# Joint Exp and Ln tables, another order on ScalarE, id masks in the norm's factor and all softplus sums on VectorE

## The chip, the cores and the metric

One core of one Trainium2 chip runs the kernel. The metric is the device time of one execution in microseconds (us), the median of three runs. Engines are called as in the profile: TensorE is PE (its weight load PEld), VectorE is DVE, ScalarE is ACT, GpSimd is POOL, SyncE is SP. TensorE's clock has two levels, 2.4 GHz and 1.2 GHz; the profile gives the granted share, 1.00 or 0.50.

## The reference, cut to what matters

2048 token ids (16 sequences of 128) pick rows of a 256-wide embedding (an id outside the vocabulary gives a zero row). On these rows runs a selective state-space block, then a layer of experts.

```python
h = one_hot(x) @ embedding                      # [16, 128, 256]
u = layernorm(h)                                # residual of the block
xn = (u - mean(u)) * rsqrt(var(u) + eps) * ln_w + ln_b
xc, z = split(xn @ W_in.T)                      # 512 channels each
xconv = silu(conv_b + causal_conv(xc, 4 taps))
dt, B, C = split(xconv @ W_xproj.T, [16, 32])
dt = softplus(dt @ W_dt.T + b_dt)
# 16 states for each of 512 channels, scanned over 128 positions
hs = scan(exp(dt * -exp(A_log)), dt * B * xconv)
y = (sum_n(hs * C) + xconv * Dskip) * silu(z)
h = h + y @ W_out.T + u
h = h + experts(layernorm(h))                   # 8 experts, two for each token
```

## The kernel before

The program has three stages. The **front** computes all that is not a scan, for four groups of four sequences (512 tokens; `GT` = 4 sequences, `NG` = 4 groups, `ND` = 4 tiles of 128 channels). The **scan loop** goes through 4 x 16 x 4 tiles of 128 channels by 512 tokens. The **expert stage** sorts tokens by expert and runs 39 tiles. The change touches only the front and the loop's first waits.

Each engine has its own program, written out by hand, and the engines meet by semaphores: `wait_ge` holds an engine in its order, `then_inc` counts up when an instruction is done. There is no planner. All matrices are fp32, and one product of 128 rows by 512 columns stands as two instructions in the trace.

**SyncE** loads `ids`, then five tensors (`first_in`: the input norm's weights, `W_in`, the convolution), then seven (`weights_in`), then stores C of each group as it comes (L339) and starts the loop's loads.

**GpSimd** sends four indirect gathers for each group (`emb_in[g]`), and computes for each group powers of the variance (`roots`: the factor of both norms in one, `rstd1_ready`, and the factor that restores the residual, `rstd_ready`). Its order is gather 0, gather 1, roots 0, gather 2, roots 1, gather 3, roots 2, roots 3. Then come the softplus sums `add_up`: softplus(v) is taken as relu(v) + ln(1 + e) + a correction, with e = exp(-|v|) and the correction e - ((e + 1) - 1). GpSimd adds the last two and the first for groups 0 to 2 and one tile of group 3, 512 wide, and VectorE the remaining three tiles.

**VectorE**: statistics of a group (`statistics_in`), norms (`norms_in`), residual (`residual_in`), three taps of the convolution for four tiles (`convs`, L877), `corrections`; at the end `first_dtu`, `first_dtuT` and its share of the sums; then it clears six columns (`columns_clear`), on which ScalarE's first decay waits.

**TensorE**, the order for each group g: four x products (`inputs`, banks 0 to 3; the fourth also waits for `proj_ready` of the group before, whose bank it takes), `steps(g-1)` (turns B, then dt from a projection with 16 rows), four z products, `turn_rows(g+1)`, `project(g)`.

**ScalarE**: id masks of 128x256 (L575), copies of the turned norm with weight and bias (`turned`, L581), `conv_start` (L588), `step_in` (|v| and relu(v), L616 and L617), `conv_out` (Silu, L593), `gate_of` (Silu, L597), `project_out` (L603), `b_out` (L607), `log_table` (a one-element Ln, L621), `step_log` (Exp over 128x2048 at L625, Ln at L629), the Exp of `a_sb` (L668). An activation function needs its table set loaded; the build puts a load of a set ahead of the first activation that the loaded set does not serve. In groups 1 to 3 `log_table`, `step_log` and then `project_out(g)` stand behind the gates. The decays of the loop are at L699, its weighting with B at L693.

Of the kernel before, what the change touches and what calls it, by code (L numbers as in the profile page):

```python
# [39 lines left out]
def tower_kernel(nc, ids, emb_w, ln_w, ln_b, w_in, conv_w, conv_b, w_xp, w_dt, b_dt, a_log, d_skip,  # L40
# [30 lines left out]
    LAST_ADDS = 1  # L71
    DT_POOL, DT_DVE = (NG - 1) * ND + LAST_ADDS, ND - LAST_ADDS
# [27 lines left out]
    with ctx:  # L100
# [56 lines left out]
        def carve(*shape):  # L157
# [121 lines left out]
            corr_ready dt_ready dt2_ready  # L279
# [35 lines left out]
        def _(sp):  # L315
# [17 lines left out]
            for dst, src in first:  # L333
                sp.dma_start(dst, src, allow_slow_non_contiguous=True).then_inc(s["first_in"], 16)
            for dst, src in loads:
                sp.dma_start(dst, src, allow_slow_non_contiguous=True).then_inc(s["weights_in"], 16)
# [83 lines left out]
        def _(pool):  # L420
# [28 lines left out]
            def roots(g):  # L449
                pool.wait_ge(s["stats_ready"], g + 1)  # L450
                nc.gpsimd.tensor_tensor(rstd_in[:, g, :, :], spread_in[:, g, :, :], power[:, :, :],
                                        ALU.pow).then_inc(s["rstd1_ready"], 1)
                chain.then(nc.gpsimd.tensor_tensor(back_in[:, g, :], spread_in[:, g, 1, :], half_power[:, :], ALU.pow))
                chain.settle()
                pool.wait_ge(s["rstd1_ready"], g + 1)
                nc.gpsimd.tensor_tensor(back_in[:, g, :], back_in[:, g, :], rstd_in[:, g, 0, :],
                                        ALU.mult).then_inc(s["rstd_ready"], 1)

# [4 lines left out]
            def add_up(g, quarters):  # L463
                pool.wait_ge(s["ln_ready"], g + 1)
                pool.wait_ge(s["corr_ready"], g + 1)
                for d in quarters:
                    chain.then(nc.gpsimd.tensor_tensor(sp_l[:, d, :], sp_l[:, d, :], sp_t[:, d, :], ALU.add))
                chain.settle()
                for d in quarters:
                    nc.gpsimd.tensor_tensor(dt_sb[:, g, d, :], dt_sb[:, g, d, :], sp_l[:, d, :],  # L470
                                            ALU.add).then_inc(s["dt_ready"], 1)

            gather(0)
            gather(1)
            roots(0)
            gather(2)
            roots(1)
            gather(3)
            roots(2)
            roots(3)  # L480
            for g in range(NG - 1):
                add_up(g, range(ND))
            add_up(NG - 1, range(LAST_ADDS))


# [77 lines left out]
        def _(act):  # L563
# [7 lines left out]
            def mask(g):  # L571
                act.wait_ge(emb_in[g], 16 * GT)
                act.wait_ge(s["ok_ready"], 1)
                for i in range(g * GT, g * GT + GT):
                    nc.scalar.activation(h_res[:, i, :], h_res[:, i, :], ACT.Copy,  # L575
                                         scale=id_ok[:, i:i + 1]).then_inc(s["masked"], 1)

# [42 lines left out]
            def log_table():  # L620
                nc.scalar.activation(warm[:, :], ident[:, 0:1], ACT.Ln, bias=1.0).then_inc(s["warmed"], 1)  # L621

            def step_log(g):
                chain.settle()
                nc.scalar.activation(sp_e, sp_e, ACT.Exp, scale=-1.0).then_inc(s["exp_ready"], 1)  # L625
                act.wait_ge(s["exp_ready"], g + 1)
                if g > 0:
                    act.wait_ge(s["dt_ready"], g * ND)
                nc.scalar.activation(sp_l, sp_e, ACT.Ln, bias=1.0).then_inc(s["ln_ready"], 1)  # L629

            mask(0)
            mask(1)
# [4 lines left out]
            mask(2)  # L637
            mask(3)
            for d in range(ND):
                conv_out(0, d)  # L640
            for d in range(ND - 1):
                gate_of(0, d)
            turned(1)
            gate_of(0, ND - 1)
            project_out(0)
            act.wait_ge(s["weights_in"], 16 * LOADS)
            for g in range(1, NG):
# [3 lines left out]
                step_in(g - 1, 0)  # L651
                step_in(g - 1, 1)
                conv_out(g, 0)
                conv_out(g, 1)
                step_in(g - 1, 2)
                step_in(g - 1, 3)
                conv_out(g, 2)
                conv_out(g, 3)
                for d in range(ND - 1):
                    gate_of(g, d)  # L660
                if g + 1 < NG:
                    turned(g + 1)
# [897 lines left out]
```

## Time and profile before

| | |
|---|---|
| median of three runs | 847.37 us (847.04 to 848.75) |
| the profiled execution: its time, its span | 852.11 us, 850.3 us |
| busy share: TensorE, VectorE, ScalarE, GpSimd | 87%, 63%, 67%, 57% |
| mean granted clock of TensorE | 0.940 |
| start to the first decay (front) | 157.21 us |
| busy in the first 160 us: PE, DVE, ACT, POOL | 118.17, 85.10, 107.72, 65.07 us |
| chain that ended last, whole span | PE 62%, ACT 23%, DVE 6%, POOL 3%, issue 3% |
| table loads of ScalarE in the front | 17 of 1283 ns |

The span is cut by what runs in it: the front to 157.21, the scan loop to about 500, lists and the expert tiles to the end. Engines' busy shares are means over all three. The chain is followed back from the last instruction; in the front it passes from engine to engine, so its order in time says more than its shares.

### The profile page before, as it was taken

To read this page: it belongs to the slowest core of one execution; us is meant where nothing else is said; L and a number is where in the kernel's file an instruction comes from. 1 tells how busy PE (TensorE), PEld (TensorE's weight loads), DVE (VectorE), ACT (ScalarE), POOL (GpSimd) and SP (SyncE) were. 2 spreads that over 40 slices of the span, in tenths; PEclk is the share of its full clock that TensorE was granted. 3 is DMA by queue.
4 is the path that set the end of the run, shared out by engine and by line. 5 is a ranking of instruction groups with operands and counts; after the bars stand their busy time and mean duration, and the time that the engine had idled before them with its cause. 6 is when DMAs were issued, how large, how long until landed. Compare 5 with 4: busy or idle time off the path is not lost.

```text
span 850.3 us, 14854 instructions
## 1 busy us (share of the span) xinstructions
PE 740.2 (87%) x4834; PEld 627.1 (74%) x4835; DVE 532.4 (63%) x875; ACT 571.4 (67%) x859; POOL 488.0 (57%) x303
## 2 busy tenths in 40 slices
PE   0998995589889998999899982799999999999994
PEld 0443433468678987898789872789999999999993
DVE  3765246899899989998999957723333333333331
ACT  2667787899999999999999911154444444444430
POOL 7424045699999999999999940023333333333332
PEclk9997886599999999999999996699999999999998
DMA  6200001012121124312431505237322222222221
GB/s 135 47 3 2 0 3 39 13 50 61 40 62 51 51 88 154 105 52 88 150 104 51 194 1 198 15 93 218 82 34 35 34 36 37 37 37 37 37 31 19
DMA packets 45677, 53.65 MB, mean 63 GB/s; under 512 B 15376, under 2 KB 33168, under 8 KB 45504
## 3 DMA queue, kind: packets, MB, share of 16 engines
q1 hardware_dynamic: 37376, 40.74, 16.0%
q0 software_dynamic: 8256, 12.33, 8.8%
q8 instruction: 26, 0.43, 0.2%
q14 instruction: 19, 0.16, 0.1%
HBM read 43.61 MB, written 9.44 MB: 62 GB/s over the span
## 4 chain that ended last, share of the span: by engine, by line
PE 62%; ACT 23%; DVE 6%; POOL 3%; issue 3%; DMA 1%; POOLq 0%; DVEq 0%; ACTq 0%
PE bank L1231 48%; ACT arena L693 9%; ACT arena L699 9%; PE bank L1314 6%; PE bank L1326 5%; POOL h_res L445 1%; DMA h_res<-in_embedding,id_u 1%; PE bank L1490 1%; DVE arena L957 1%; ACT arena L625 1%; PE bank L1335 1%; DVE hT L957 1%; POOL rows_sb L493 0%; ACT arena L684 0%; DVE arena L945 0%
## 5 line engine op out<-in xcount | busy, mean ns | idle before, releaser
L957 DVE TENSOR_TENSOR_SCAN arena<-arena,bank 128x512 f32<-128x512 f32 x170 | 199.0, 1205 | 9.5 <-POOL g_own L493 2.5
L693 ACT ACTIVATE arena<-arena 128x512 f32<-128x512 f32 x256 | 181.6, 712 | 4.9 <-PE bank L1314 4.0
L1314 PE MATMUL bank<-ident,arena 128*128 128x128 f32 x1024 | 160.0, 280 | 28.4 <-ACT arena L693 18.5
L699 ACT ACTIVATE arena<-arena 128x508 f32<-128x508 f32 x256 | 180.4, 707 | 0.0
L541 POOL DMA_INDIRECT out<-rows_sb,to_u x39 | 61.9, 1587 | 174.3 <-DVE from_u L1146 87.4
L1314 PEld LDWEIGHTS bank<-ident,arena 128*128 128x128 f32 x1024 | 120.6, 144 | 51.6 <-ACT arena L693 23.9
L1231 PEld LDWEIGHTS bank<-xT,arena 128*128 128x128 f32 x1248 | 147.7, 195 | 4.7 <-ACT hT L794 1.9
L1231 PE MATMUL bank<-xT,arena 128*128 128x128 f32 x1248 | 148.2, 278 | 2.2 <-ACT xT L781 2.2
L493 POOL TENSOR_TENSOR rows_sb<-hT,c_bc 128x1024 f32<-128x1024 f32 x43 | 102.0, 2373 | 10.0 <-DVE hT L957 8.3
L957 DVE TENSOR_TENSOR_SCAN hT<-arena,bank 128x512 f32<-128x512 f32 x86 | 101.2, 1204 | 7.3 <-PE bank L1314 2.5
L493 POOL TENSOR_TENSOR g_own<-arena,c_bc 128x1024 f32<-128x1024 f32 x43 | 102.1, 2375 | 5.0 <-DVE arena L957 3.4
L493 POOL TENSOR_TENSOR arena<-arena,c_bc 128x1024 f32<-128x1024 f32 x42 | 99.8, 2375 | 5.1 <-DVE arena L957 2.7
L1153 DVE TENSOR_TENSOR bank<-bank,b1T 128x512 f32<-128x512 f32 x78 | 54.6, 700 | 73.1 <-PE bank L1231 73.1
L786 ACT ACTIVATE arena<-arena 128x2048 f32 x39 | 74.5, 1910 | 34.6 <-SPq L414 26.4
L1165 DVE TENSOR_TENSOR rows_sb<-bank,h_res 128x256 f32<-128x256 f32 x39 | 16.6, 425 | 104.7 <-PE bank L1231 104.7
L1231 PE MATMUL bank<-arena,hT 128*128 x320 | 72.5, 380 | 1.1 <-DVE rows_sb L1167 1.1
L1231 PE MATMUL bank<-hT,arena 128*128 128x512 f32 x128 | 67.9, 690 | 5.5 <-ACT rows_sb L603 4.5
L794 ACT ACTIVATE hT<-bank 128x512 f32<-128x512 f32 x40 | 23.9, 597 | 72.4 <-DVE bank L1153 72.4
L529 POOL DMA_INDIRECT rows_sb<-expert_in,from_u x39 | 38.7, 992 | 57.0 <-DVE from_u L1146 45.8
L1231 PE MATMUL bank<-arena 128*128 128x256 f32 (+2 forms) x224 | 61.0, 401 | 10.8 <-DVE arena L1134 10.2
L794 ACT ACTIVATE hact<-bank 128x512 f32<-128x512 f32 x38 | 22.7, 597 | 70.2 <-DVE bank L1153 70.2
L1231 PE MATMUL bank<-arena,hact 128*128 x304 | 68.8, 380 | 0.0
(197 smaller groups left out, 1060.0 us busy)
## 6 DMA issues: line engine op xcount, KB each, us to landing
c_bc<-c_rows SPq DMA_DIRECT2D x64, 256.0 KB, 3.2
arena<-in_w SPq DMA_DIRECT2D x16, 1024.0 KB, 6.8
expert_in<-hact SPq DMA_DIRECT2D x4, 512.0 KB, 4.4
out<-h_res SPq DMA_DIRECT2D x4, 512.0 KB, 5.3
arena<-in_w_in SPq DMA_DIRECT2D x1, 1024.0 KB, 5.2
h_res<-in_b SPq DMA_DIRECT2D x1, 1024.0 KB, 9.5
rows_sb<-expert_in,from_u POOLq DMA_INDIRECT x39, 2.9
out<-rows_sb,to_u POOLq DMA_INDIRECT x39, 3.8
```

What stands on the lines that cost most here:

```text
L493: nc.gpsimd.tensor_tensor(g_pair[u // 2 % 3], h_pair[u // 2 % 3], bc(c_bc[:, q % CSL, :], 1, 2, GW), ALU.mult).then_inc(s["g_ready"], 2)
L529: nc.gpsimd.indirect_dma_start(out=xt[:, k, :], out_offset=None, in_=x2_dram, in_offset=bass.IndirectOffsetOnAxis(ap=from_u[k][:, :], axis ...
L541: nc.gpsimd.indirect_dma_start(out=sum_dram, out_offset=bass.IndirectOffsetOnAxis(ap=to_u[k][:, :], axis=0), in_=yt[:, k, :], in_offset=No ...
L693: nc.scalar.activation(wT[:, q % WSL, j, :], dtuT[:, j, :], ACT.Copy, scale=bT[:, j, q:q + 1]).then_inc(s["wT_ready"], 1)
L699: nc.scalar.activation(seqs(decay[u % ASL])[:, :, 1:L], seqs(dt_sb[:, g, d, :])[:, :, 1:L], ACT.Exp, scale=a_sb[:, d, n:n + 1]).then_inc(s ...
L786: nc.scalar.activation(w1_now[:, k, :, :], w1_sb[:, bass.ds(e, 1), :, :].rearrange("p a k h -> p (a k) h"), ACT.Copy).then_inc(s["w1_moved ...
L794: nc.scalar.activation(hid[k][:, bass.ts(b, BANK)], up_ps[b][:, :], ACT.Gelu_apprx_tanh).then_inc(s["hid_ready"], 1)
L957: nc.vector.tensor_tensor_scan(h_buf[u % HSL], decay[u % ASL], dbt_ps[u % DSL][:, :], 0.0, ALU.mult, ALU.add).then_inc(s["scan_ready"], 1)
L1153: nc.vector.tensor_tensor(up_ps[b][:, :].rearrange("p (k t) -> p k t", t=P), up_ps[b][:, :].rearrange("p (k t) -> p k t", t=P), b1T[:, bas ...
L1231: return nc.tensor.matmul(dst, lhsT, rhs, start=first, stop=last)
L1314: ins = nc.tensor.transpose(dbt_ps[u % DSL][:, bass.ts(j, P)], wT[:, q % WSL, j, bass.ts(d, P)], ident[:, :])
L1326: ins = nc.tensor.matmul(y_ps[d][:, bass.ts(j, P)], g_buf[u % GSL][:, bass.ts(j, P)], ident[:, :], start=(n == 0 and j == 0), stop=(n == N ...
```

## The change

- ScalarE loads the set `natural_log_exp_and_others` by name ahead of each group's Exp (`step_exp`); `log_table` is gone, and Ln (`step_log`) is a step of its own. In groups 1 and 2 the order is now: step_in of all four tiles, conv_out of all four, step_exp, turned, step_log, gates, project_out. In group 3 the gates come ahead of step_exp, and project_out ahead of step_log.
- The id masks leave ScalarE. `roots` multiplies the factor of both norms by `id_ok`, so the normed rows are zero for a bad id; GpSimd then masks the four rows of the residual in one 128x1024 product (`mask`), behind the norms and ahead of `residual_in`.
- GpSimd's order is gather 0, 1, roots 0, mask 0, gather 2, 3, roots 1, mask 1, roots 2, mask 2, roots 3, mask 3. It has no softplus sums.
- VectorE waits for the gathered rows directly, takes statistics of the next group ahead of the residual of this one, and does both sums of each group 2048 wide (`add_up`). `first_dtu` moves ahead of `corrections(2)`.
- SyncE issues the seven later loads when group 0's rows are in.

The waits on `dt_ready` count one per group instead of one per tile.

```diff
@@ -68,8 +68,6 @@
...
     Y_LAG = 4
-    LAST_ADDS = 1
-    DT_POOL, DT_DVE = (NG - 1) * ND + LAST_ADDS, ND - LAST_ADDS
     FIRST_LOADS, LOADS = 5, 7
...
@@ -332,6 +330,7 @@
...
         sp.dma_start(dst, src, allow_slow_non_contiguous=True).then_inc(s["first_in"], 16)
+    sp.wait_ge(emb_in[0], 16 * GT)
     for dst, src in loads:
...
@@ -448,39 +447,38 @@
...
         pool.wait_ge(s["stats_ready"], g + 1)
-        nc.gpsimd.tensor_tensor(rstd_in[:, g, :, :], spread_in[:, g, :, :], power[:, :, :],
-                                ALU.pow).then_inc(s["rstd1_ready"], 1)
+        chain.then(nc.gpsimd.tensor_tensor(rstd_in[:, g, 1, :], spread_in[:, g, 1, :], power[:, 0, :], ALU.pow))
+        chain.settle()
+        nc.gpsimd.tensor_tensor(rstd_in[:, g, 1, :], rstd_in[:, g, 1, :], id_ok[:, bass.ts(g, GT)],
+                                ALU.mult).then_inc(s["rstd1_ready"], 1)
+        chain.then(nc.gpsimd.tensor_tensor(rstd_in[:, g, 0, :], spread_in[:, g, 0, :], power[:, 0, :], ALU.pow))
         chain.then(nc.gpsimd.tensor_tensor(back_in[:, g, :], spread_in[:, g, 1, :], half_power[:, :], ALU.pow))
         chain.settle()
-        pool.wait_ge(s["rstd1_ready"], g + 1)
         nc.gpsimd.tensor_tensor(back_in[:, g, :], back_in[:, g, :], rstd_in[:, g, 0, :],
...
+    def mask(g):
+        pool.wait_ge(s["xn_ready"], g * GT + GT)
+        nc.gpsimd.tensor_tensor(h_res[:, bass.ts(g, GT), :], h_res[:, bass.ts(g, GT), :],
+                                bc(id_ok[:, bass.ts(g, GT)], 2, GT, C), ALU.mult).then_inc(s["masked"], 1)
     def past():
...
         pool.sem_inc(s["pool_turns"], 1)
-    def add_up(g, quarters):
-        pool.wait_ge(s["ln_ready"], g + 1)
-        pool.wait_ge(s["corr_ready"], g + 1)
-        for d in quarters:
-            chain.then(nc.gpsimd.tensor_tensor(sp_l[:, d, :], sp_l[:, d, :], sp_t[:, d, :], ALU.add))
-        chain.settle()
-        for d in quarters:
-            nc.gpsimd.tensor_tensor(dt_sb[:, g, d, :], dt_sb[:, g, d, :], sp_l[:, d, :],
-                                    ALU.add).then_inc(s["dt_ready"], 1)
...
     gather(1)
+    pool.wait_ge(s["ok_ready"], 1)
     roots(0)
+    mask(0)
     gather(2)
+    gather(3)
     roots(1)
-    gather(3)
+    mask(1)
     roots(2)
+    mask(2)
     roots(3)
-    for g in range(NG - 1):
-        add_up(g, range(ND))
-    add_up(NG - 1, range(LAST_ADDS))
+    mask(3)
...
@@ -568,13 +566,6 @@
...
-    def mask(g):
-        act.wait_ge(emb_in[g], 16 * GT)
-        act.wait_ge(s["ok_ready"], 1)
-        for i in range(g * GT, g * GT + GT):
-            nc.scalar.activation(h_res[:, i, :], h_res[:, i, :], ACT.Copy,
-                                 scale=id_ok[:, i:i + 1]).then_inc(s["masked"], 1)
     def turned(g):
...
@@ -617,59 +608,55 @@
...
-    def log_table():
-        nc.scalar.activation(warm[:, :], ident[:, 0:1], ACT.Ln, bias=1.0).then_inc(s["warmed"], 1)
-    def step_log(g):
+    def step_exp(g):
+        nc.scalar.preload_act_table_set("natural_log_exp_and_others")
         chain.settle()
         nc.scalar.activation(sp_e, sp_e, ACT.Exp, scale=-1.0).then_inc(s["exp_ready"], 1)
+    def step_log(g):
         act.wait_ge(s["exp_ready"], g + 1)
         if g > 0:
-            act.wait_ge(s["dt_ready"], g * ND)
+            act.wait_ge(s["dt_ready"], g)
         nc.scalar.activation(sp_l, sp_e, ACT.Ln, bias=1.0).then_inc(s["ln_ready"], 1)
-    mask(0)
-    mask(1)
     act.wait_ge(s["first_in"], 16 * FIRST_LOADS)
...
         conv_start(0, d)
-    mask(2)
-    mask(3)
     for d in range(ND):
         conv_out(0, d)
-    for d in range(ND - 1):
+    turned(1)
+    for d in range(ND):
         gate_of(0, d)
-    turned(1)
-    gate_of(0, ND - 1)
     project_out(0)
...
         b_out(g - 1)
-        step_in(g - 1, 0)
-        step_in(g - 1, 1)
-        conv_out(g, 0)
-        conv_out(g, 1)
-        step_in(g - 1, 2)
-        step_in(g - 1, 3)
-        conv_out(g, 2)
-        conv_out(g, 3)
-        for d in range(ND - 1):
+        for d in range(ND):
+            step_in(g - 1, d)
+        for d in range(ND):
+            conv_out(g, d)
+        if g + 1 < NG:
+            step_exp(g - 1)
+            turned(g + 1)
+            step_log(g - 1)
+            if g == 1:
+                act.wait_ge(s["a_bounded"], 1)
+                nc.scalar.activation(a_sb, a_sb, ACT.Exp).then_inc(s["a_exp"], 1)
+        for d in range(ND):
             gate_of(g, d)
         if g + 1 < NG:
-            turned(g + 1)
-        gate_of(g, ND - 1)
-        log_table()
-        step_log(g - 1)
-        if g == 1:
-            act.wait_ge(s["a_bounded"], 1)
-            nc.scalar.activation(a_sb, a_sb, ACT.Exp).then_inc(s["a_exp"], 1)
-        project_out(g)
+            project_out(g)
+        else:
+            step_exp(g - 1)
+            project_out(g)
+            step_log(g - 1)
     b_out(NG - 1)
...
         step_in(NG - 1, d)
+    step_exp(NG - 1)
     step_log(NG - 1)
...
@@ -723,8 +710,7 @@
...
         with_b(w)
-    act.wait_ge(s["dt_ready"], DT_POOL)
-    act.wait_ge(s["dt2_ready"], DT_DVE)
+    act.wait_ge(s["dt_ready"], NG)
     for u in range(DECAY_LEAD // 2):
...
@@ -836,8 +822,8 @@
...
     def statistics_in(g):
+        dve.wait_ge(emb_in[g], 16 * GT)
         for j in range(GT):
-            dve.wait_ge(s["masked"], g * GT + j + 1)
             chain.then(nc.vector.bn_stats(st[:, j, :], h_res[:, g * GT + j, :]))
...
@@ -859,7 +845,7 @@
...
         dve.wait_ge(s["rstd_ready"], g + 1)
-        dve.wait_ge(s["xn_ready"], g * GT + GT)
+        dve.wait_ge(s["masked"], g + 1)
         for j in range(GT):
...
@@ -906,15 +892,22 @@
...
+    def add_up(g):
+        dve.wait_ge(s["ln_ready"], g + 1)
+        dve.wait_ge(s["corr_ready"], g + 1)
+        chain.then(nc.vector.tensor_tensor(sp_l, sp_l, sp_t, ALU.add))
+        chain.settle()
+        nc.vector.tensor_tensor(dt_sb[:, g, :, :], dt_sb[:, g, :, :], sp_l, ALU.add).then_inc(s["dt_ready"], 1)
     statistics_in(0)
     norms_in(0)
+    statistics_in(1)
     residual_in(0)
-    statistics_in(1)
     dve.wait_ge(s["first_in"], 16 * FIRST_LOADS)
...
     norms_in(1)
+    statistics_in(2)
     residual_in(1)
-    statistics_in(2)
     dve.wait_ge(s["weights_in"], 16 * LOADS)
...
@@ -922,30 +915,25 @@
...
     norms_in(2)
+    statistics_in(3)
     residual_in(2)
-    statistics_in(3)
     corrections(0)
+    add_up(0)
     dve.wait_ge(s["a_exp"], 1)
...
     corrections(1)
+    add_up(1)
     convs(3)
+    first_dtu()
     corrections(2)
-    first_dtu()
+    add_up(2)
     first_dtuT()
-    corrections(NG - 1)
-    dve.wait_ge(s["ln_ready"], NG)
-    dve.wait_ge(s["corr_ready"], NG)
-    rest = slice(LAST_ADDS, ND)
-    chain.then(nc.vector.tensor_tensor(sp_l[:, rest, :], sp_l[:, rest, :], sp_t[:, rest, :], ALU.add))
-    chain.settle()
-    for d in range(LAST_ADDS, ND):
-        nc.vector.tensor_tensor(dt_sb[:, NG - 1, d, :], dt_sb[:, NG - 1, d, :], sp_l[:, d, :],
-                                ALU.add).then_inc(s["dt2_ready"], 1)
-    dve.wait_ge(s["dt_ready"], DT_POOL)
-    dve.wait_ge(s["dt2_ready"], DT_DVE)
+    corrections(3)
+    add_up(3)
+    dve.wait_ge(s["dt_ready"], NG)
     for k in range(ASL):
...
```

## Rows read from the trace of the kernel before

**Rows 1.** Chain of waits, front: start us, length us, what
```profile
7.30 5.11 DMA h_res<-in_embedding,id_u
...
15.43 1.68 POOL rstd_in L451
...
30.76 3.70 DMA h_res<-in_embedding,id_u
...
65.62 1.28 ACT L621
...
155.92 1.28 ACT L699
```

**Rows 2.** TensorE in order of time: start, length, line, operands, [idle before <-releaser]
```profile
21.66 16.73 PE L1231 MATMUL bank<-hT,arena 128*128 128x512 f32 x32 [1.05 <-ACT hT L581]
...
39.83 3.67 PE L1231 MATMUL bank<-arena 128*128 128x512 f32 x8 [0.57 <-ACT arena L593]
43.34 7.03 PE L1231 MATMUL bank<-hT,arena 128*128 128x512 f32 x16
...
50.73 3.70 PE L1231 MATMUL bank<-rows_sb,arena 16*128 16x512 f32 x8
54.36 8.83 PE L1231 MATMUL bank<-hT,arena 128*128 128x512 f32 x16
...
67.34 5.31 PE L1231 MATMUL bank<-hT,arena 128*128 128x512 f32 x12
75.66 3.78 PE L1231 MATMUL bank<-hT,arena 128*128 128x512 f32 x4 [3.01 <-ACT rows_sb L603]
...
80.23 7.19 PE L1231 MATMUL bank<-rows_sb,arena 16*128 16x512 f32 x8
...
100.96 5.31 PE L1231 MATMUL bank<-hT,arena 128*128 128x512 f32 x12
107.72 1.99 PE L1231 MATMUL bank<-hT,arena 128*128 128x512 f32 x4 [1.45 <-ACT rows_sb L603]
...
110.07 4.78 PE L1231 MATMUL bank<-rows_sb,arena 16*128 16x512 f32 x8
```

**Rows 3.** Stretches: length, busy of each engine, clock; the last DVE alone
```profile
54.00:58.00 4.00, 4.00 (x7) 1.58 (x6) 3.86 (x10) 4.00 (x8) 0.00 (x0) 0.57 0.02 4
76.00:92.00 16.00, 16.00 (x22) 6.29 (x22) 11.23 (x20) 11.52 (x19) 7.95 (x7) 0.50 0.01 2
...
43.34:67.34 24.00, 13.34 (x30) 0.93 0.01 2
```

**Rows 4.** ScalarE in order of time, the same columns
```profile
3.19 1.28 ACT L575 ACT_TABLE_LOAD   x1 [3.04 <-DVE id_ok L829]
...
20.09 1.42 ACT L581 ACTIVATE hT<-bank,arena 128x512 f32<-128x512 f32 x2
...
57.50 1.20 ACT L593 ACTIVATE arena<-arena 128x512 f32<-128x512 f32 x2
...
68.43 1.91 ACT L625 ACTIVATE arena<-arena 128x2048 f32<-128x2048 f32 x1
...
75.03 0.58 ACT L603 ACTIVATE rows_sb<-bank 128x512 f32<-128x512 f32 x1
...
124.21 0.60 ACT L597 ACTIVATE arena<-bank 128x512 f32<-128x512 f32 x1 [1.12 <-PE bank L1231]
```

**Rows 5.** Groups by line and shape, front: count | busy us, mean ns
```profile
L894 DVE TENSOR_TENSOR arena<-arena 128x2048 f32<-128x2048 f32 x4 | 9.2, 2292 | 0.1
...
L901 DVE TENSOR_TENSOR arena<-arena 128x512 f32<-128x512 f32 x4 | 5.7, 1483 | 0.0
...
L892 DVE TENSOR_SCALAR arena<-arena 128x2048 f32<-128x2048 f32 x4 | 4.9, 1227 | 38.9 <-ACT arena L625 22.6 <-issue 16.3
...
L453 POOL TENSOR_TENSOR back_in<-spread_in,half_power 128x4 f32<-128x4 f32 x4 | 4.2, 1042 | 0.0
```

**Rows 6.** The page's groups: GpSimd's broadcast product in the loop
```profile
L493 POOL TENSOR_TENSOR rows_sb<-hT,c_bc 128x1024 f32<-128x1024 f32 x43 | 102.0, 2373 | 10.0 <-DVE hT L957 8.3
```

More of the change, by code:

```diff
@@ L278, in tower_kernel @@
             xconv_ready z_done zgate_ready projected proj_ready c_stored steps_done step_read exp_ready ln_ready
-            corr_ready dt_ready dt2_ready
+            corr_ready dt_ready
             b_turned bT_ready dtu_turned dtuT_ready wT_ready dbt_ready
@@ L890, in corrections @@
                 if g > 0:
-                    dve.wait_ge(s["dt_ready"], g * ND)
+                    dve.wait_ge(s["dt_ready"], g)
                 chain.then(nc.vector.tensor_scalar(sp_t, sp_e, 1.0, -1.0, ALU.add, ALU.add))
@@ L898, in first_dtu @@
                 dve.wait_ge(s["xconv_ready"], NG * ND)
-                dve.wait_ge(s["dt_ready"], ND)
+                dve.wait_ge(s["dt_ready"], 1)
                 for d in range(ND):
```

## The prediction

> **What bounds the kernel now.** The table of stretches comes first: the front, from the first instruction to the first decay, takes 157.21 us of the 850.3 us span; behind it lie the scan loop and the expert tiles, which no line of the diff touches. So the question is only how early the front ends. The chain of waits says what it is made of [rows 1]: a gather (5.11 us at the start, while other loads ran; 3.70 us when it was alone), long runs of TensorE, and table loads of ScalarE of 1.28 us each (one ahead of `Ln`, one at 142.86, one at 155.92 right ahead of the first decays). Then TensorE in order of time [rows 2]: from 21.66 to 72.6 it hardly stops. Group 1's x half starts at 43.34 and group 2's at 67.34, a period of 24.0. The next, 67.34 to 100.96, takes 33.6. In it TensorE stands 3.01 us for ScalarE's copy L603 (`project_out(1)`), which frees the bank of the fourth x product. After that stop the clock is granted at 0.50, the lower of its two levels (1.2 of 2.4 GHz), from 76 to 92 [rows 3], and the time-step products take 7.19 where the same eight took 3.70 in group 1. Last, ScalarE in order of time [rows 4] shows why L603 is late: it stands behind `log_table` and `step_log`, that is behind three table loads, an `Exp` and a `Ln` of 1.91 each, and one load more for `a_sb`. From the end of the last z product at 124.21 (the gate starts there) to the first decay at 157.21 is a tail of 33.0 in which ScalarE, VectorE, TensorE and ScalarE again take turns.
>
> So: TensorE sets the front while it is fed, ScalarE's order makes it stop, and at the end the softplus chain sets it. Everything below is measured against these times of the profiled execution (852.11 us; the median of the three runs is 847.37, so I take the gain off the median unscaled).
>
> **Part 1, start to the first x product (gain 1.4).** The seven late loads are now issued when group 0's gather has landed. The gather's last instruction goes out at 7.30; it landed 5.11 later (12.41) beside these loads, and 3.70 is what it took alone [rows 1]. I take 11.0; the other end is 12.41, no gain. Statistics start on it at once instead of behind four masks: they end about 2.1 later (13.1), GpSimd is free of gather(1) at 13.24. The first factor is now one pow of 4 columns, 1.04 (L453) and a small product, some 0.25, instead of one of 8 columns that let VectorE go at 17.11 [rows 5]. Norms start at 14.8 instead of 17.14. TensorE's turning starts as the norms end, 1.5 later, 16.35; the first half of it is out 1.1 later, 17.45. Now a price that the diff does not show: ScalarE's first activation is `turned(0)`, and the first one carries the table load. Where does a load stand? At L575 the program waits for the gather and then for `id_ok`; the load went at 3.19, released by `id_ok`, nine us before the gather was in [rows 4]. So a load stands behind the wait that is written last. For `turned(0)` that is the turned rows: 1.28 lands on the path. Then two copies as now (1.42) and 0.15: the first x product starts at 20.3 instead of 21.66. Gain 1.4; between 0 and 1.4 by the gather.
>
> The loads moved behind the gather are seven issues of about 0.5 on SyncE and land some 10 us after 11.0; the first user waits at about 39, so 15 us cover them. gather(2) and gather(3) now stand behind `mask(0)` on GpSimd: a 128x1024 product, 2.37 by the nearest row (L493) [rows 6]. GpSimd: roots(0) to 17.2, mask to 19.6, eight gathers of 1.25 to 29.9, roots(1) first result 31.3; `norms_in(1)` asks at 35.2. Cover 3.9. Masks 1 to 3 run beside VectorE's statistics and only hold `residual_in`, with 2 us or more to spare each.
>
> **Part 2, group 0 (gain 0.57).** The Silus no longer stand behind masks 2 and 3, so TensorE's 0.57 wait at 39.83 goes [rows 2]; its work up to there is the same.
>
> **Part 3, groups 1 to 3 (gain 13.0).** After `conv_out` ScalarE now loads the joint set once (1.28), does `Exp`, `turned`, `Ln` (the set serves both), loads Silu's set once and gates. In old times: conv_out(1) ends 58.7, Exp 61.9, turned(2) when TensorE has turned, 63.7 to 65.1, Ln 67.0, a_sb 67.2, load 68.5, four gates 70.7, `project_out(1)` ends 71.2 instead of 75.6. The fourth x product is due at 72.6: no stop. What is late next is VectorE: Ln ends 67.0, two 2048-wide sums of 2.29 each (by L894, the same shape) end 71.6, then convs(2) from 71.9, just as their bank copies start; they end at 80.4, and conv_out(2) behind step_in is due at the same time. Its Exp and `turned(3)` then have 2 us to spare. So TensorE sets the period: group 2 takes 24.0 like group 1 instead of 33.6, gain 9.6. Group 3, x start to last z: 19.85 as in group 1 (43.34 to 63.19) [rows 2] instead of 23.25 (100.96 to 124.21), gain 3.4. Sum 13.0. The last z ends at 124.2 - 1.4 - 0.57 - 13.0 = 109.2; call it T.
>
> The clock in this: in group 1 it was granted at 0.57 from 54 to 58, after products whose stationary side has 16 rows and with no stop before them, then 1.00 again [rows 3]; that stays in the 24.0. The Trainium skill ("TensorE: Matmul & The Clock Gate", Part 1) says that whatever is issued in the first busy stretch after an idle one runs at the lower clock. By it, too, taking the stop away keeps groups 2 and 3 like group 1.
>
> **Part 4, the tail (33.0 becomes 23.7, gain 9.3).** T: last gate 0.6, joint load 1.28, Exp 1.91: T+3.8. project_out(3) now follows here, T+4.4 (it waited for Ln at T+9.1 before); Ln T+6.3. VectorE: first_dtu lies between T and T+3.8 (four sums of 512: 0.57 each scaled from L894, up to 1.48, the L901 row beside a busy GpSimd [rows 5]; 2.3 to 5.9, so up to 2.1 late); corrections(2) 1.23 + 2.29: T+7.4. That frees step_in(3): eight activations of 0.58, T+12.0. Then the named load is issued again though the set is in: 1.28 or nothing; I count it. Exp T+15.2; corrections(3) T+18.8; two sums 4.6, T+23.4; memsets 0.3: T+23.7. The first decay finds `Exp` in the loaded set, so the 1.28 at 155.92 is gone. TensorE's steps(3) have to end by T+10.9: they start at T+4.4 after a stop of 0.8 only; at full clock 0.9 + 3.70, at half 1.1 + 7.19, which costs up to 1.9 [rows 2].
>
> First decay: 109.2 + 23.7 = 132.9 instead of 157.21, gain 24.3. 847.37 - 24.3 = **823.1 us**.
>
> How loads count: 17 become 8, but they are not worth 9 x 1.28, since most lay beside TensorE. A row puts a load's price at 1.28 with the next activation right behind. The Trainium skill ("ScalarE: Activation LUTs", What ACT_TABLE_LOAD costs) gives about 2.66 for a switch, a drain with it; the trace does not show that second part, and by it the three loads gone from the tail would be worth 8.0 instead of 3.8.
>
> **Rivals.**
> (a) The clock falls in groups 2 and 3 as before although the stop is gone. For it: eight products at 4.78 in group 3 after a stop of only 1.45 [rows 2]. Against: group 1. Price: group 2 steps 7.19 for 3.70 and z by its rows some 0.6 more, 4.1; group 3 1.1 + 0.6; tail 1.9. 7.7: 830.8.
> (b) VectorE becomes the bound. Its old work per group is 13.34 busy [rows 3], corrections add 1.23 + 2.29 and the sums 4.6: 21.4 against 24.0. Were all of it 17% dearer beside other engines, 25.0 a group (two groups) and the tail 1.2: +3.2, 826.3. For it: convs(2) start within 0.1 of their input.
> (c) Slower. The masks on GpSimd repeat one scalar along the inner dimension, a form that no row shows. All of norms and residuals wait for them in order. With m us each, the lateness is (m - 6.3) + (m - 4.5) + (m - 4.7) + (m - 6) once all are positive; it eats 24.3 at m = 11.5, five times the 2.37 row; at m = 12 the time is 849. Against: L493 repeats an operand as well. The Trainium skill ("GPSIMD Engine Reference", Specifications) says that GpSimd and VectorE share interfaces when VectorE reads two SBUF inputs; L901 at 1.48 each agrees, but the masks run beside statistics, and the sums leave GpSimd.
> (d) The loads are not saved: the joint set is not kept for `Ln` or for the decays. Then 1.28 in each tail step: +3.8, 826.9.
>
> **How the numbers follow.** Forecast 0.63, (a) 0.15, (b) 0.11, (c) 0.03, (d) 0.05, within 0.2% for reasons unseen 0.03. The forecast's own range: low end the second named load free (1.3) and each group's lower clock shorter (1.8 in all), 820.0; high end no gain from the gather, 1.4, and first_dtu or steps(3) late, 2.1, 826.6. The range to be held takes in (a), (b) and (d): 819.5 to 831. A measurement tells 0.2% (1.7 us) from no change. Faster 0.94, same 0.03, slower 0.03.
>
> **What would show it.** L603 of group 1 ends before TensorE's fourth x product is due and no stop of TensorE above 1 us stands between 25 and 110; x starts 24 apart; a load of ScalarE between the first turning and `turned(0)`; no load ahead of the first decays at about 133; the clock at 1.00 in each group but for some 4 us. Wrong if gaps ahead of GpSimd's masks or VectorE's residuals appear on the chain, if the period of groups 2 and 3 is above 26, or if the loop behind the front got longer.

## The result, and the profile after

The changed kernel takes **827.42 us** (median of 4 runs, 826.68 to 827.84); the kernel before, run beside it, 847.76 us (847.04 to 848.75). The ratio is 0.975 (95% interval 0.973 to 0.977): 20.3 us less. The forecast was 823.1 us, 24.3 less; it named the side and the places, and took about 4 us too much off. The measured time lies above the forecast's own high end (826.6) and inside the range to be held only by the room that was left there for the rivals.

The profiled execution of after took 827.62 us with a span of 825.9 us. Its first decay, which ends the front, is at 133.67 us (forecast 132.9; before 157.21). Behind it lie 692.2 us, before 693.1: the loop and the experts kept their length within 0.9. So nearly all of the gain is in the front.

TensorE in order of time, the lines that answer to [rows 2] (start, length, line, operands, idle before and its releaser):

```profile
20.64 16.89 PE L1219 MATMUL bank<-hT,arena 128*128 128x512 f32 x32 [2.12 <-ACT hT L572]
...
41.69 7.03 PE L1219 MATMUL bank<-hT,arena 128*128 128x512 f32 x16
...
65.69 7.03 PE L1219 MATMUL bank<-hT,arena 128*128 128x512 f32 x16
...
73.08 3.69 PE L1219 MATMUL bank<-rows_sb,arena 16*128 16x512 f32 x8
76.71 8.83 PE L1219 MATMUL bank<-hT,arena 128*128 128x512 f32 x16
...
89.68 7.03 PE L1219 MATMUL bank<-hT,arena 128*128 128x512 f32 x16
...
113.93 0.66 PE L1255 MATMUL bank<-ident,rows_sb 128*128 128x128 f32 x4 [0.96 <-ACT rows_sb L594]
```

The line 67.34 of before ran 12 instructions and stopped 3.01 for L603; here 16 run through from 65.69. From 20.64 to the end of `project(3)` no line has an idle time noted. x products start at 41.69, 65.69 and 89.68: 24.0 apart each time, as forecast. What is left of stops is 0.96 ahead of the last `steps`, where 5.70 stood.

ScalarE (the lines that answer to [rows 4]; L594 is the old L603, L612 the named load, L614 Exp, L620 Ln, L588 the gate, L686 the decay):

```profile
17.76 1.28 ACT L572 ACT_TABLE_LOAD   x1 [17.61 <-PE bank L1228]
19.05 1.45 ACT L572 ACTIVATE hT<-bank,arena 128x512 f32<-128x512 f32 x2
...
58.36 1.91 ACT L614 ACTIVATE arena<-arena 128x2048 f32<-128x2048 f32 x1
...
63.35 1.91 ACT L620 ACTIVATE arena<-arena 128x2048 f32<-128x2048 f32 x1
...
65.42 1.28 ACT L588 ACT_TABLE_LOAD   x1
...
68.64 0.63 ACT L594 ACTIVATE rows_sb<-bank 128x512 f32<-128x512 f32 x1
...
109.58 0.60 ACT L588 ACTIVATE arena<-bank 128x512 f32<-128x512 f32 x1 [1.12 <-PE bank L1219]
...
121.82 1.28 ACT L612 ACT_TABLE_LOAD   x1
...
133.67 1.33 ACT L686 ACTIVATE arena<-arena 128x508 f32<-128x508 f32 x2 [3.15 <-DVE arena L938]
```

`project_out(1)` is at 68.64 to 69.3; the fourth x product was due at 70.9. The first line is the price that the diff does not show: the first activation's load begins when the turned rows are there (17.61 idle, released by TensorE) and holds the copies to 19.05. The load at 121.82 is the second named one. The first decay has no load ahead of it.

TensorE's clock (stretch: length, busy, granted clock, DMA share, GB/s), to be held against [rows 3]:

```profile
52.00:56.00 4.00, 4.00 (x7) 0.73 0.02 4
56.00:76.00 20.00, 20.00 (x55) 0.97 0.01 2
76.00:80.00 4.00, 4.00 (x7) 0.72 0.00 0
```

After each run of 16-row products the clock falls for a part of the z products (0.73, 0.72) and comes back; the 16 us at 0.50 of before are gone.

### The profile page after: what moved, and what is told of

The parts are those of the page before. It is cut to its first block, busy times and chain, and to the rows that moved or that the text cites. A ratio compares the mean times of both kernels' runs of the same rounds, so it can differ in the third digit from the quotient of the medians.

```text
span 825.9 us, 14806 instructions
## 1 busy us (share of the span) xinstructions
PE 727.1 (88%) x4834; PEld 623.4 (75%) x4835; DVE 540.5 (65%) x879; ACT 551.8 (67%) x831; POOL 465.3 (56%) x289
## 4 chain that ended last, share of the span: by engine, by line
PE 66%; ACT 21%; DVE 7%; POOL 2%; issue 2%; DMA 1%; POOLq 0%; DVEq 0%; ACTq 0%
PE bank L1219 51%; ACT arena L680 9%; ACT arena L686 9%; PE bank L1302 7%; PE bank L1314 6%; PE bank L1478 1%; DVE arena L945 1%; POOL rows_sb L491 1%; POOL arena L507 1%; PE bank L1323 1%; DVE arena L880 1%; DMA h_res<-in_embedding,id_u 0%; ACT arena L614 0%; PE bank L1228 0%; DVE hT L945 0%
## 5 line engine op out<-in xcount | busy, mean ns | idle before, releaser
L1302 PE MATMUL bank<-ident,arena 128*128 128x128 f32 x1024 | 161.3, 282 | 27.8 <-ACT arena L680 19.4
L686 ACT ACTIVATE arena<-arena 128x508 f32<-128x508 f32 x256 | 180.0, 705 | 3.1 <-DVE arena L938 3.1
L1219 PE MATMUL bank<-hT,arena 128*128 128x512 f32 x128 | 64.5, 664 | 2.1 <-ACT hT L572 2.1
```

The costliest lines, as they stand in the source:

```text
L686: nc.scalar.activation(seqs(decay[u % ASL])[:, :, 1:L], seqs(dt_sb[:, g, d, :])[:, :, 1:L], ACT.Exp, scale=a_sb[:, d, n:n + 1]).then_inc(s ...
L1219: return nc.tensor.matmul(dst, lhsT, rhs, start=first, stop=last)
L1302: ins = nc.tensor.transpose(dbt_ps[u % DSL][:, bass.ts(j, P)], wT[:, q % WSL, j, bass.ts(d, P)], ident[:, :])
```

## The experiments

Ten runs follow. The changed kernel ran only beside the result; these ran in three sets on three chips, where the kernel before had medians of 846.64, 848.34 and 846.76. So a difference of about 1 us from the 827.42 of the changed kernel rests on the traces and not on the medians.

**before_again** and **before_third** are the kernel before, unchanged.

> The kernel before, unchanged, profiled once more. Open: the two profiled spans differ by 24.4 us (850.3 to 825.9), the medians by only 20.3; the profiled execution of before was 852.11 us, its other runs 847.0 to 848.8. Theory A (the front's length before is not one number: after TensorE's stop in group 2 the clock stays at 0.50 for a stretch that differs from run to run, 16 us in the profiled one): this profile shows a front about 4 us shorter than 157.2, with the difference between 75 and 97 us, and loop and experts as before. Theory B (the scan loop or the expert tiles of the profiled execution were slow): the front ends at 157 again and the stretches behind it are 4 us shorter than 693.1.

> The kernel before, unchanged, profiled a third time. The first profiled execution had its first decay at 157.2, the second at 147.0, with the same stops of TensorE (3.0, 1.5, 5.7 us) and different clocks behind them. Theory A: this one too has the three stops within 0.1 us of those, its first decay anywhere from 147 to 157, and the difference stands in the z products and the 16-row products of groups 1 to 3 (7.1 against 8.8 to 9.5, and 3.7 against 7.2). Rival: the stops themselves differ by us, and with them the front.

before_again took 841.08 us, its first decay at 147.04; before_third 848.65 us, 153.78. The other 33 runs of the kernel before lie between 839.36 and 852.72; the four of the changed kernel within 1.2 us. The same lines of before_again:

```profile
55.40 7.13 PE L1231 MATMUL bank<-hT,arena 128*128 128x512 f32 x16
...
66.67 5.31 PE L1231 MATMUL bank<-hT,arena 128*128 128x512 f32 x12
75.01 1.98 PE L1231 MATMUL bank<-hT,arena 128*128 128x512 f32 x4 [3.03 <-ACT rows_sb L603]
...
77.36 3.93 PE L1231 MATMUL bank<-rows_sb,arena 16*128 16x512 f32 x8
81.22 8.55 PE L1231 MATMUL bank<-hT,arena 128*128 128x512 f32 x16
...
93.92 5.31 PE L1231 MATMUL bank<-hT,arena 128*128 128x512 f32 x12
```

and of before_third:

```profile
67.19 5.31 PE L1231 MATMUL bank<-hT,arena 128*128 128x512 f32 x12
75.52 3.38 PE L1231 MATMUL bank<-hT,arena 128*128 128x512 f32 x4 [3.02 <-ACT rows_sb L603]
...
79.27 4.75 PE L1231 MATMUL bank<-rows_sb,arena 16*128 16x512 f32 x8
83.94 9.43 PE L1231 MATMUL bank<-hT,arena 128*128 128x512 f32 x16
...
97.52 5.31 PE L1231 MATMUL bank<-hT,arena 128*128 128x512 f32 x12
```

The stops are the same in all three (3.01, 3.03, 3.02 ahead of the fourth x product of group 2). What differs is how fast the work behind them runs: `steps(1)` took 7.19, 3.93 and 4.75, the z products of group 2 9.46, 8.55 and 9.43, those of group 1 8.83, 7.13 and 8.83. From 76 to 92 us the clock was granted at 0.50, 0.89 and 0.71:

```profile
76.00:92.00 16.00, 16.00 (x43) 7.39 (x42) 10.91 (x20) 13.41 (x23) 7.32 (x6) 0.89 0.00 1
```

```profile
76.00:92.00 16.00, 16.00 (x30) 6.36 (x30) 11.24 (x20) 11.96 (x21) 7.83 (x7) 0.71 0.01 2
```

So the front of before was 147 to 157 us long in three executions, and the clock makes the difference: the waits differ by little (before_again starts 0.9 later and waits 1.69 instead of 0.57 in group 0). Theory A holds, B falls (behind the first decay lie 693.1, 692.3 and 693.1 us). Cut at the same points, in us. The tail starts at the last gate, in before_again and before_third at the end of the last z product, at most 0.04 earlier.

| | to the first x product | group 0 | group 1 | group 2 | group 3 to its last z | tail | first decay |
|---|---|---|---|---|---|---|---|
| before, [rows 2, 4] | 21.66 | 21.68 | 24.00 | 33.62 | 23.25 | 33.00 | 157.21 |
| before_again | 22.60 | 21.77 | 22.30 | 27.25 | 20.08 | 33.04 | 147.04 |
| before_third | 21.61 | 21.58 | 24.00 | 30.33 | 23.22 | 33.04 | 153.78 |
| after | 20.64 | 21.05 | 24.00 | 23.99 | 19.90 | 24.09 | 133.67 |
| forecast | 20.3 | 21.1 | 24.0 | 24.0 | 19.85 | 23.7 | 132.9 |

**stop_back.** Does the stop bring the clock down?

```diff
+                if g == 1:
+                    for k in range(4):
+                        nc.scalar.activation(g_own[:, :, :], zgate[:, 0, 0:2, :], ACT.Copy).then_inc(s["warmed"], 1)
+                        act.wait_ge(s["warmed"], k + 1)
                 if g + 1 < NG:
                     project_out(g)
```

> The changed kernel with four idle copies of 128x1024 (some 1.1 us each) on ScalarE ahead of project_out(1), so that L603's answer comes about 3 us after the fourth x product of group 2 is due: TensorE's stop of before, alone, in the kernel that has no other. Forecast's pricing (stop 3.0 and, behind it, a clock at 0.50 for 16 us that costs 6.6 more, from the profiled execution of before): about 837 us. Theory A (the stop costs its 3 us always, the clock behind it falls in some executions and not in others): 829.5 to 831 us with a spread over the executions of several us, where the changed kernel's own are within 1.2. Rival (the stop has nothing to do with the clock): 830.4 us and no more spread than 1.2.

830.92 us (828.50 to 833.25 over 6 runs), ratio to before 0.981 (0.978 to 0.984). The profiled one, 832.97:

```profile
64.89 5.31 PE L1223 MATMUL bank<-hT,arena 128*128 128x512 f32 x12
72.87 3.65 PE L1223 MATMUL bank<-hT,arena 128*128 128x512 f32 x4 [2.67 <-ACT rows_sb L594]
...
76.89 4.47 PE L1223 MATMUL bank<-rows_sb,arena 16*128 16x512 f32 x8
81.30 9.71 PE L1223 MATMUL bank<-hT,arena 128*128 128x512 f32 x16
...
95.15 7.03 PE L1223 MATMUL bank<-hT,arena 128*128 128x512 f32 x16
```

The stop came out at 2.67. By the medians it costs 3.5, by the slowest run 5.8, by the fastest 1.1, and the runs spread over 4.8 us: within theory A's figures and far from the forecast's pricing (837). In this trace group 2 takes 30.26 (64.89 to 95.15) instead of 23.99: 2.67 of stop and 3.6 of slower work behind it. The fourth x product ran at 3.65 instead of 1.98, `steps(1)` at 4.47 instead of 3.69. Four traces now have a stop of about 3 us at this place. Behind it the fourth x product took 3.78, 3.38 and 3.65 (clock at 0.50 soon after), but 1.98 in before_again, where the clock was granted at 1.00 from 74 to 80. So the clock fell right behind the stop in three of four. That the stop brings it down is likely and not shown: how often it does is not settled by six runs, and the kernels without such a stop in groups 1 to 3 spread over 0.9 to 3.6 us themselves (4 or 6 runs each), which also leaves the rival of an unchanged clock (830.4 us) open by the median.

**joint_set_only** (before, one edit) and **order_only** (after, without the named loads) part the change in two.

```diff
             def log_table():
-                nc.scalar.activation(warm[:, :], ident[:, 0:1], ACT.Ln, bias=1.0).then_inc(s["warmed"], 1)
+                nc.scalar.preload_act_table_set("natural_log_exp_and_others")
```

> Before, with one edit: the one-element Ln that loaded the log table is replaced by the named load of the joint set; ScalarE's order, the masks and the sums stay. Theory A (TensorE's stops and the serial tail set the front): in group 1 L603 moves from 75.0 to about 70.9, ahead of the 72.6 at which the fourth x product is due, so TensorE's stops in groups 2 and 3 and the low clock behind them go (9 to 13 us less), and the tail loses 5 loads and the small Ln, 6.6 us. Gain 16 to 20 us, so most of the change's 20.3: about 828 to 832 us. Theory B (the gain is the work that ScalarE no longer does, 19.6 us busy in all: 11.5 of loads, 8 of masks and the rest): 10 loads fewer, 12.8 us, about 835 us.

```diff
             def step_exp(g):
-                nc.scalar.preload_act_table_set("natural_log_exp_and_others")
                 chain.settle()
```

> The changed kernel without the named loads: each Exp and each Ln gets its own set again, 14 loads in the front instead of 8. Order, masks and sums as in the changed kernel. Theory A: L603 of group 1 now comes about 1 us after the fourth x product is due, so a stop of TensorE of about 1 us returns in group 2 only, and the tail has three loads more on its path, 3.8 us. With the clock falling behind the stop 4 us more. 832 to 837 us. Theory B: 6 loads more, 7.7 us: 835 us whatever TensorE does; no stop is needed for it.

joint_set_only: 834.24 us (832.77 to 835.12), 12.4 less than before beside it. Its number is rival B's, its trace is not: the stops of groups 2 and 3 are gone (x products 69.16 + 7.03 and 91.65 + 7.03 without a break), as A said. A took its gain too high, for two reasons. The 9 to 13 us of the stops were read from the profiled execution of before, as in the forecast: groups 1 to 3 take 69.7 here, 11.2 less than in that execution but only 6.3 less than in the mean of the three. And the tail is 29.1 instead of 26.4: with ScalarE earlier, GpSimd's sums are late. ScalarE of joint_set_only:

```profile
132.47 1.91 ACT L629 ACTIVATE arena<-arena 128x2048 f32<-128x2048 f32 x1 [1.64 <-POOL arena L470]
...
142.31 1.33 ACT L699 ACTIVATE arena<-arena 128x508 f32<-128x508 f32 x2 [4.37 <-DVE arena L950]
```

Ln of group 3 waits 1.64 for L470, GpSimd's last sum of group 2, and the decays wait 4.37 for L950, VectorE's clearing of the columns behind the sums of group 3. TensorE also stopped 2.90 ahead of the last steps, which then ran at 7.19.

order_only: 827.23 us (826.55 to 830.11), no different from the changed kernel: with the new order, the named loads (6 loads fewer) are worth nothing that the medians can tell. The 1.19 stop that A foresaw is there:

```profile
64.08 5.31 PE L1218 MATMUL bank<-hT,arena 128*128 128x512 f32 x12
70.58 1.98 PE L1218 MATMUL bank<-hT,arena 128*128 128x512 f32 x4 [1.19 <-ACT rows_sb L594]
```

But it fell into an execution whose z products of groups 1 and 2 took 7.13. Its first decay is at 134.92, 1.25 later than in after, and the stretch behind it is 1.0 shorter (691.2 us), so the two profiled executions end alike. Of the three loads put down to the tail only the one ahead of the decays (133.63 to 134.92) delays them; those ahead of Ln lie beside VectorE's corrections. Expected were 832 to 837: too much, both in the tail and for the clock. B's 7.7 us for six loads is further off. So each half alone takes the long stop away, and they do not add: joint set 12.4, order with masks and sums 19.4 (846.64 - 827.23), both together 20.3. Of the second half, sums_back, masks_back and late_loads_back below take out 1.8, nothing and 1.1; what is left falls to ScalarE's order, which was not run alone.

**sums_back.** GpSimd gets the sums of groups 0 to 2 again:

```diff
             roots(3)
+            add_up(0)      # on GpSimd, 512 wide, eight instructions, as before
             mask(3)
+            add_up(1)
+            add_up(2)
...
             corrections(2)
-            add_up(2)      # on VectorE, and likewise for groups 0 and 1
```

> The changed kernel with the softplus sums of groups 0 to 2 back on GpSimd, 512 wide, eight instructions a group; group 3 on VectorE, 2048 wide. Theory A: VectorE has more room, GpSimd's eight at 1.24 to 1.65 take 10 to 12 us a group; the sums of group 2 begin at 117.1 behind its corrections and end at 127 to 129, while Ln of group 3 wants its buffer at 125.05: the tail grows by 2 to 4 us, 829.5 to 831.5 us. Rival (the sums had to leave GpSimd, contention of the two engines slows convs all over the front): convs 10 to 20% longer in groups 2 and 3 and TensorE's period above 24, 833 us or more. Third: nothing measurable, within 1 us of 827.4.

829.18 us (828.28 to 829.88), 1.8 more than the changed kernel. GpSimd (two lines), then VectorE (one):

```profile
93.50 5.07 POOL L478 TENSOR_TENSOR arena<-arena 128x512 f32<-128x512 f32 x4
...
121.29 5.05 POOL L478 TENSOR_TENSOR arena<-arena 128x512 f32<-128x512 f32 x4
```

```profile
92.97 8.42 DVE L881 SCALAR_TENSOR_TENSOR arena<-bank,arena 128x508 f32<-128x508 f32 x12 [5.90 <-ACT arena L597]
```

GpSimd ends at 126.3 and Ln waits for it; the tail takes 26.36 instead of 24.09, as theory A has it (2 to 4 more), and the decay comes at 135.06 instead of 133.67. The time is 0.3 below A's range. The convolutions of group 3 (92.97 to 101.39) took 8.42 beside GpSimd's sums of group 1 (until 98.6) as they did without them (8.42 and 8.41 in after): no contention there, the rival falls.

**masks_back.** `mask(0)` and `mask(1)` on ScalarE ahead of `turned(0)`, `mask(2)`, `mask(3)` behind the bank copies, none on GpSimd; statistics wait for them again.

> The changed kernel with the id masks back on ScalarE (16 of 128x256, ahead of the first turning and behind the first bank copies), and VectorE's statistics waiting for them; the factor is still multiplied by id_ok. Theory A (the masks' move bought almost nothing at the start, because the first activation then carries the table load behind the turned rows): the load goes back to 3.2 us, off the path; turned(0) waits for mask(1) until about 19, the first x product starts at about 20.5 against 20.64; in group 0 TensorE waits about 0.6 us for the Silus again. Within 1 us of the changed kernel (827.4). Rival (the masks were on the path with their 3.9 us and more): 830 us or more.

826.98 us (825.32 to 827.50): the masks' move bought nothing that is measured. The load was back at 3.37, and turned(0) waited for mask(1) instead; the first x product started at 20.38 against 20.64. One thing did not come: TensorE's 0.6 us of waiting in group 0. Masks 2 and 3 stand ahead of the Silus again, but end at 33.69 (36.19 in before, where mask 3 waited 0.55 for its rows), and TensorE waits less than 0.1.

**late_loads_back** takes `sp.wait_ge(emb_in[0], 16 * GT)` out.

> The changed kernel without SyncE's wait for group 0's rows: the seven late loads go out at once, beside the gather. Theory A: the gather of group 0 lands at about 12.4 instead of 11.35, all behind it moves by the same 0.9 to 1.0 us: 828.4 us. Rival (GpSimd is busy with the second gather until 13.2 anyway, so the first one may land later for free): within 0.3 us of 827.4, first pow at 13.7 to 14.0.

828.49 us (826.78 to 828.95). Statistics began at 12.22 instead of 11.37 and the first decay came at 134.51, 0.84 later: theory A. By the medians it is 1.1, within what the clock does between runs; the traces carry this one.

**no_load_on_path** and **tail_halves.**

```diff
             def step_exp(g):
-                nc.scalar.preload_act_table_set("natural_log_exp_and_others")
+                if g < NG - 1:
+                    nc.scalar.preload_act_table_set("natural_log_exp_and_others")
...
+            nc.scalar.preload_act_table_set("silu_and_others")
             act.wait_ge(s["first_in"], 16 * FIRST_LOADS)
             turned(0)
```

> The changed kernel with Silu's set loaded by name as ScalarE's first instruction and without the named load ahead of the last Exp, whose set is in. Theory A (both loads lie on the chain at full length): 1.28 at the start and 1.28 in the tail, first decay at 131.1 instead of 133.7, about 824.9 us. Rival (a named load of a set that is in costs nothing, or the start hides it): only one of them, 826.1 us, or none.

823.67 us (822.53 to 825.73), 3.7 less than the changed kernel. The first x product starts at 19.28 (1.36 earlier) and the tail takes 22.67 (106.87 to 129.54) instead of 24.09 (1.42 less): both loads lay on the chain at full length (0.2 of the 1.36 is an earlier gather). In the trace the first decay is 4.13 earlier; another 1.2 of it lies in group 0 (19.84 instead of 21.05): its products ran 15.69 instead of 16.89, the clock's share. By the medians the two loads give 3.7 where 2.5 was expected; the 1.2 between lies within what the clock does from run to run.

tail_halves has these edits too and the tail in another order:

```diff
+                if g + 1 == NG:
+                    step_exp(g - 1)
                 for d in range(ND):
                     gate_of(g, d)
...
-            for d in range(ND):
-                step_in(NG - 1, d)
-            step_exp(NG - 1)
-            step_log(NG - 1)
+            for h in range(2):
+                half = slice(2 * h, 2 * h + 2)
+                step_in(NG - 1, 2 * h)
+                step_in(NG - 1, 2 * h + 1)
+                chain.settle()
+                nc.scalar.activation(sp_e[:, half, :], sp_e[:, half, :], ACT.Exp, scale=-1.0).then_inc(s["exp_ready"], 1)
...
```

(Ln, corrections and sums of group 3 go by the same halves; `corrections(2)` comes ahead of `first_dtu`; the joint set is loaded between the gates and `project_out(3)`; all four `dtuT_copy` are on ScalarE.)

> As no_load_on_path, and the tail rearranged: Exp of group 2 ahead of group 3's gates (so one Silu load more, beside TensorE), Exp, Ln, corrections and sums of group 3 in two halves of 1024, all four first copies of turned inputs on ScalarE. Theory A (VectorE's serial work and ScalarE's serial Exp make the tail): corrections(2) ends near 112 instead of 117.0, step_in(3) starts about 1.5 earlier, VectorE runs without a stop from the sums of group 2 on; first decay about 5 us ahead of the changed kernel's 133.7 beside the 1.28 of the start: 126.5 to 128, 820 to 822 us. Rival (TensorE's last products and copies become the bound): 823 us or more.

**820.76 us** (820.15 to 821.02), ratio to before 0.968 (0.965 to 0.972): 6.7 us below the changed kernel. VectorE of its tail:

```profile
112.83 2.29 DVE L911 TENSOR_TENSOR arena<-arena 128x2048 f32<-128x2048 f32 x1 [1.14 <-ACT arena L621]
115.15 2.29 DVE L913 TENSOR_TENSOR arena<-arena 128x2048 f32<-128x2048 f32 x1
117.55 0.69 DVE L950 TENSOR_SCALAR arena<-arena 128x1024 f32<-128x1024 f32 x1
118.28 1.23 DVE L952 TENSOR_TENSOR arena<-arena 128x1024 f32<-128x1024 f32 x1
...
125.28 1.23 DVE L960 TENSOR_TENSOR arena<-arena 128x1024 f32<-128x1024 f32 x1
```

From 112.83 on VectorE has no idle line; the first decay is at 126.85. This tail is VectorE's serial work now.

## Why the prediction was right, and where it missed

- **What bounds the front**: right. TensorE is fed without a break, 24.0 a group, and the softplus chain sets the end.
- **The range**: 827.4 is 0.8 above the forecast's own high end. It lies in the range to be held because room had been added there for rivals, none of which came; that it fell inside is in part luck.
- **Part 1, 1.4**: 1.02 (21.66 to 20.64). The gather landed at 11.35, not 11.0. The load behind the turned rows was there, 1.28, and no_load_on_path took 1.36 back (0.2 of it an earlier gather) by moving it.
- **The masks' cover**: right. On GpSimd a mask took 1.89, less than the 2.37 of [rows 6]; roots(1)'s first result was at 30.56 against 31.3. Rival (c) is out. masks_back adds what the sum did not say in one place: at the start the load behind the turned rows costs what the masks had cost. One step missed without harm: `residual_in(3)` waited 2.08 for mask 3 (81.75) where 2 us to spare were expected, but VectorE then waited another 0.9 for the Exp that it needs next.
- **Part 2, 0.57**: 0.63, and the wait is gone. That the masks alone made it is not so: in masks_back they stand ahead of the Silus again and it stayed away. What differs from before there is that the rows of group 3 are in earlier.
- **Part 3, 13.0**: this is the term that was mis-sized. It came out at 13.0 against the profiled execution of before, and at 1.7 and 9.7 against the other two (sum of the groups 1 to 3: 80.87, 69.63, 77.55; after 67.89). The mean is 8.1. The stop of 3 us is in all three and the 16 us at 0.50 in one. The prediction saw that this execution stood 4.7 us above the median and took its whole gain off the median all the same; the 6.6 us of slow clock in group 2 were charged to every run. A gain priced by a low-clock stretch of one execution needs a lower end for the runs without it. Such an end, 3.0 of stop instead of 9.6, would have given 829.7, and the measured 827.4 lies between. With the means of the three traces the parts add to 19.0 (1.3, 0.6, 8.1 and 8.9), near the 20.3 by the medians.
- **Group 1's slow z products kept** in the sum: right, 8.83 in each group of after. Here the page "TensorE: Matmul & The Clock Gate" (Part 1) of the Trainium skill was drawn on for groups 2 and 3 being like group 1 once the stop is gone; the trace of after agrees (3.69 and 8.83 in both). A stop was not followed by the lower clock each time, though: behind that of 3.03 in before_again the fourth x product ran at full clock (1.98), and in joint_set_only the z products of group 1 took 10.15 with no stop ahead of them.
- **Part 4, 9.3**: 8.9. first_dtu took 2.50 (the low end), steps(3) ran 3.69 (full clock) and hid. corrections(2) ended at 116.98 (T+7.4), Exp of group 3 at 125.0, T+15.4; the second named load cost its full 1.28. From then VectorE ran without idling to 133.3.
- **What a load costs**: the Trainium skill ("ScalarE: Activation LUTs", What ACT_TABLE_LOAD costs) has about 2.66 for a switch. Two loads taken off the chain gave 1.36 and 1.42, so here the measurement decides for 1.28 and not 2.66.
- **Rivals**: (a) did not come: `steps(1)` and `steps(2)` ran 3.69 in after and at most 4.38 in the traces without the stop of 3 us, not 7.19. But the fall behind them is not fixed either: the z products took 7.13 to 10.15 in such traces. (b) is out: VectorE waited for Ln in groups 1 and 2 (1.36 and 1.37), not the reverse. (d) is out: joint set kept for Ln and decays.

## What to carry to other kernels

The stop of TensorE had the same length in every trace of before, and the slow clock behind it differed from one execution to the next: profile the kernel before two or three times before pricing a stretch at the lower clock. Look at which activation becomes an engine's first when work ahead of it is moved away: its table load goes with it, behind the wait that was written last, and a preload by name ahead of the waits takes it off the path. Two edits that each free the same bank in time do not add; the one that was left in beside the other (the named loads) was worth nothing that the medians could tell.

## What the runs showed of the hardware

- A load of a set that is already in costs the same 1.28 us as any (121.82 in after; without it the tail is 1.42 shorter).
- GpSimd's 128x1024 product with one operand repeated along the inner dimension took 1.89 or 1.90 us in every mask, against 2.37 for the loop's with another pattern beside VectorE's scans.
- A 128x4 product on GpSimd took 2.27 us beside VectorE's correction of 128x2048, and 0.20 elsewhere:

```profile
43.03 0.20 POOL L457 TENSOR_TENSOR back_in<-back_in,rstd_in 128x4 f32<-128x4 f32 x1
...
61.72 2.27 POOL L457 TENSOR_TENSOR back_in<-back_in,rstd_in 128x4 f32<-128x4 f32 x1
```

- GpSimd's sums did not slow VectorE's convolutions, which read one operand from a bank (8.42 with and without). They did slow the four norms of 128x256 in joint_set_only (L857: 2.66 beside L470, which ran until 84.4, against 1.37 in before). And [rows 5] has VectorE's sums of two arena operands at 1483 ns beside GpSimd's, and four took 2.50 (625 ns each) in after without them. The Trainium skill ("GPSIMD Engine Reference", Specifications) names VectorE's instructions with two SBUF inputs for such contention; the sums agree with it.
